# Attention plus adapters on one core: moving half of the first wo splits into the last projection block

**Trace summary.** How to read it: one execution, slowest core, us unless ns; L and a number is a source line. 1 busy time by engine, 2 the same in 40 slices (tenths; PEclk the granted TensorE clock), 3 DMA queues, 4 the chain that set the end, 5 groups by cost and what they waited for, 6 DMA issues and landing times.

```text
span 1435.3 us, 29943 instructions
## 1 busy us (share of the span) xinstructions
PE 1413.3 (98%) x8726; PEld 1247.7 (87%) x8726; DVE 1110.8 (77%) x2418; ACT 974.3 (68%) x2275; POOL 562.4 (39%) x567
## 2 busy tenths in 40 slices
PE   9999999998899999999999999999999999999999
PEld 6888888877799999999988999999998888888886
DVE  6898898859999999999999999999993522214753
ACT  5677777759988888888898888888884322213420
POOL 1677777744444444444443444444440000000000
PEclk9999999999999999999999999999999999999999
DMA  7334344589677777777899999877756343331001
GB/s 263 105 111 143 112 126 144 153 274 280 187 200 210 211 209 211 212 213 209 219 301 241 230 229 231 225 207 211 214 166 139 85 122 103 83 141 51 0 1 59
DMA packets 269726, 245.15 MB, mean 171 GB/s; under 512 B 38210, under 2 KB 237138, under 8 KB 266130
## 3 DMA queue, kind: packets, MB, share of 16 engines
q1 hardware_dynamic: 236946, 145.55, 36.5%
q0 software_dynamic: 30912, 88.45, 21.9%
q10 hardware_dynamic: 1728, 9.44, 1.7%
HBM read 210.33 MB, written 27.26 MB: 166 GB/s over the span
## 4 chain that ended last, share of the span: by engine, by line
PE 88%; DVE 7%; issue 2%; ACT 2%; DMA 1%; SPq 0%; ACTq 0%; POOL 0%; DVEq 0%; POOLq 0%
PE o_ps L808 14%; PE pt_ps L788 7%; PE mm L743 5%; PE mm L747 5%; PE mm L744 5%; PE sc L777 4%; PE sc L779 4%; PE sc L778 4%; PE out_ps L828 4%; PE out_ps L830 4%; PE out_ps L829 4%; PE bank L907 3%; PE bank L903 3%; PE bank L899 3%; PE tn L759 2%
## 5 line engine op out<-in xcount | busy, mean ns | idle before, releaser
L1848 POOL DMA_INDIRECT vc<-in_vcache,vrow x256 | 267.2, 1044 | 382.4 <-PE o_ps L808 323.3
L808 PEld LDWEIGHTS o_ps<-pT,vc 128*128 128x128 f32 x2048 | 267.3, 191 | 22.9 <-ACT pT L1141 2.2
L808 PE MATMUL o_ps<-pT,vc 128*128 128x128 f32 x2048 | 270.5, 275 | 0.6 <-ACT pT L1141 0.6
L1105 ACT ACTIVATE probs<-probs,rows 128x544 f32<-128x544 f32 x256 | 192.0, 750 | 35.7 <-DVE rows L1409 35.7
L1409 DVE CUSTOM_DVE_ANT_0 probs<-sc,mask 128x544 f32<-128x544 f32 x256 | 184.7, 721 | 30.4 <-PE sc L779 29.0
L1141 ACT COPY pT<-pt_ps 128x512 f32<-128x512 f32 x256 | 149.7, 585 | 64.9 <-PE pt_ps L788 64.7
L1438 DVE TENSOR_TENSOR kl<-kc,k_hi 128x544 fp32r<-128x544 f32 x256 | 184.4, 720 | 3.7 <-ACT k_hi L1120 3.7
L777 PE MATMUL sc<-k_hi,q_lo 128*128 128x256 f32 (+1 forms) x512 | 168.2, 328 | 12.8 <-DVE kl L1438 12.4
L1120 ACT CAST k_hi<-kc 128x544 fp32r<-128x544 f32 x256 | 163.1, 637 | 0.0
L743 PE MATMUL mm<-w_hi,xt_lo 128*128 128x512 f32 x384 | 158.0, 412 | 1.6 <-ACT w_hi L1063 1.5
L1827 POOL TENSOR_TENSOR rstd<-var,halfs 128x4 f32<-128x4 f32 x80 | 117.0, 1462 | 97.6 <-DVE var L1368 97.6
(11 more groups left out here) (198 smaller groups left out, 3097.6 us busy)
## 6 DMA issues: line engine op xcount, KB each, us to landing
kc<-in_kcache SPq DMA_DIRECT2D x1024, 64.0 KB
q_d<-stage SPq DMA_DIRECT2D x64, 256.0 KB, 2.4
q<-q_d POOLq DMA_DIRECT2D x64, 256.0 KB
w_raw<-in_wqkv SPq DMA_DIRECT2D x11, 1024.0 KB, 6.0
wo_raw<-in_wo ACTq DMA_DIRECT2D x8, 1024.0 KB, 7.4
w_f<-in_w_gu SPq DMA_DIRECT2D x11, 512.0 KB, 3.8
b_gu<-in_b_gu SPq DMA_DIRECT2D x32, 172.0 KB, 6.0
a_gu_raw<-b_gu SPq DMA_DIRECT2D x10, 512.0 KB, 5.3
```

The costliest lines, as they stand in the source:

```text
L808: last = nc.tensor.matmul(o_ps[:, u % 2, g * P:(g + 1) * P], vc[u % 2][:, c, D * g:D * g + D], pT[:, n % 2, c * P:(c + 1) * P], start=(g = ...
L1105: nc.scalar.activation(probs[:, n % 2, 0:KEYS], probs[:, n % 2, 0:KEYS], ACT.Exp, bias=minv[:, n % 2:n % 2 + 1], scale=-1.0, accum_out=psu ...
L1848: nc.gpsimd.indirect_dma_start(out=vc[u % 2][:, i, :], out_offset=None, in_=t["vcache"], in_offset=bass.IndirectOffsetOnAxis(ap=vrow[:, u, ...
```

**Old kernel.**

- median of 3 runs: 1438.11 us (1436.14 to 1440.64)
- profiled execution: 1437.2 us, span 1435.3 us
- PE busy: 1413.3 us (98%)
- DVE busy: 1110.8 us (77%)
- ACT busy: 974.3 us (68%)
- POOL busy: 562.4 us (39%)
- HBM: 166 GB/s over the span
- granted PE clock: 1.00

**Task.**

```
q, k, v = x @ Wq.T, x @ Wk.T, x @ Wv.T          # heads of D = 128
q, k = rope(rmsnorm(q)), rope(rmsnorm(k))
scores = q . concat(k_cache[block_table], k) * SCALE   # masked: 512 cached + 32 own keys
probs = softmax(scores)
o = probs . concat(v_cache[block_table], v)
x = x + o.reshape(b, s, 32 * 128) @ Wo.T
x = x + mlp(x); x = x + linear2(x); x = x + linear3(x)   # each with LoRA adapters
```

**Change tried.** Groups 1 and 3 of the first half (heads 4 to 7 and 12 to 15) are loaded in pass 89 once all rope work is done, and their heads are split in passes 93 (three), 94 (three) and 95 (two), on ScalarE after `norm_own(0)` in pass 93 and on VectorE after `mask_scores(1)`. Heads 0 to 3 are split at pairs 17 to 20, heads 8 to 11 at pairs 21, 23, 25 and 27; their loads stay at pair 0. In the second half head h is split at pair 138 + 3h // 2, so over pairs 138 to 160. The count that the output waits for follows the new order.

```diff
+EARLY_GROUPS = (1, 3)
+EARLY_WO = [WO_GROUP * j + i for j in EARLY_GROUPS for i in range(WO_GROUP)]
+WO_ORDER = EARLY_WO + [h for h in range(HQH) if h not in EARLY_WO]
+EARLY_PASS = {h: PASSES - 3 + i // 3 for i, h in enumerate(EARLY_WO)}
+
+
+def wo_made(half, h):
+    return HQH + h + 1 if half else WO_ORDER.index(h) + 1
...
 def wo_split_slot(half, h):
-    return TILES * PAIRS * half + h + WO_GROUP + OUT_LAG - PAIRS + 3
+    first = WO_GROUP + OUT_LAG - PAIRS + 3
+    if half == 0 and h in EARLY_WO:
+        return None
+    if half == 0:
+        return h + OUT_LAG - 2 if h < WO_GROUP else 2 * h + 5
+    return TILES * PAIRS + first + 3 * h // 2
...
-                    pe.wait_ge(wo_lo_made, HQH * (s // TILES) + h + 1)
+                    pe.wait_ge(wo_lo_made, wo_made(s // TILES, h))
...
+                if half == 0 and h in EARLY_WO:
+                    act.wait_ge(block_done, PASSES - TILES)
                 act.wait_ge(wo_in[h // WO_GROUP], 16 * (half + 1))
                 nc.scalar.copy(wo_hi[:, h], wo_raw[:, h]).then_inc(wo_hi_made, 1)
...
+                if i == PASSES - 7:
+                    act.wait_ge(roped, ROPED)
+                    for j in EARLY_GROUPS:
+                        load_wo(0, j)
+                for h in EARLY_WO:
+                    if i == EARLY_PASS[h]:
+                        split_wo(0, h)
...
-                        if n == wo_load_slot(half, j):
+                        if n == wo_load_slot(half, j) and (half, j) not in [(0, e) for e in EARLY_GROUPS]:
                             load_wo(half, j)
...
-                dve.wait_ge(wo_hi_made, HQH * half + h + 1)
+                dve.wait_ge(wo_hi_made, wo_made(half, h))
...
+                for h in EARLY_WO:
+                    if i == EARLY_PASS[h]:
+                        split_wo(0, h)
```

**Predicted.** TensorE was taken to set the pace nearly everywhere. Gains of 5.5 and 1.5 us (-7.0) against hand-over losses of 2.4 and 2.5 us (+4.9) gave -2.1 us, from 1438.1 to 1436.0 us, range 1430.5 to 1441.0 us.

**After the run.** Slower: a run takes 0.6% more time than it did.

The changed kernel takes 1447.33 us (median of 5 runs, 1445.25 to 1449.80) against 1438.98 us for the kernel before in the same comparison: 8.35 us or 0.6% slower, ratio 1.006 with a 95% interval of 1.0048 to 1.0072. The profiled execution has a span of 1445.5 us against 1435.3 us, a difference of 10.2 us.

A forecast was written before the change was run, and what follows sets the result against it.

The forecast's parts named there:

- TensorE waits for VectorE in the first pairs: First half of the attention pairs: TensorE waits 9.5 us for low parts of the keys, with VectorE running last.
- it idles only where VectorE also makes low parts of wo: Attention pairs: TensorE has no gap once they carry an output head, and idles only where VectorE also splits wo.
- a split costs ScalarE 0.615 and VectorE 0.684 us: Each split of wo takes ScalarE 0.615 us and VectorE 0.684 us, and neither engine can be bypassed.
- 5.5 us would be won in the first half: First half: eight of sixteen splits leave the stretch where TensorE waits, 8 x 0.684 us of VectorE, 5.5 us gained.
- 1.5 us would be won in the second half: Second half: splits thinned from one per pair to two per three pairs gain 1.5 of 2.8 us of waits.
- the eight splits put off the first pair by 2.4 us: Hand-over: eight copies on ScalarE, 4.0 us in a gap of 1.5 us, start the first pair about 2.4 us later.
- the loads hold back a store by an estimated 2.5 us: Hand-over: with 2 MB loading beside it, the store of values copied at 294.43 us ends 2.5 us later, delaying TensorE.
- The strongest way to the other side: Hand-over: store held back some 7 us, plus 2.4 us for the splits, only 5 us won back; about 1442.5 us.
- Slower by over 0.3%: Whole kernel: the outcome that the change makes it more than 0.3% slower, given a chance of 0.22.

**Why the prediction was wrong.**

**The main cause.** The change made the kernel 8.35 us slower because its two early loads of wo, 2 MB, were issued just ahead of a stretch in which the 16 DMA engines were busy all the time (a DMA share of 1.08 from 300 to 310 us in the kernel before), and stores of 256 KB each, of values and of turned q (q after rope and its transpose), were on the path to the first scores. With these loads alone added to the kernel before, it took 1446.44 instead of 1436.77 us. With the changed kernel's loads left out and its splits kept, it took 1435.58 us.

How the loads cost so much can be read in one view, the traffic of the hand-over, first of the kernel before (296 to 312 us) and then of the changed one (298 to 318 us):

```profile
DMA packets 4762, 5.47 MB, mean 342 GB/s; under 512 B 577, under 2 KB 3476, under 8 KB 4761
...
v_d<-stage SPq DMA_DIRECT2D x4, 256.0 KB, 6.4
...
q_d<-stage SPq DMA_DIRECT2D x2, 256.0 KB, 6.6
```

```profile
DMA packets 4388, 7.03 MB, mean 352 GB/s; under 512 B 538, under 2 KB 3025, under 8 KB 4131
...
wo_raw<-in_wo ACTq DMA_DIRECT2D x2, 1024.0 KB, 10.4
v_d<-stage SPq DMA_DIRECT2D x4, 256.0 KB, 9.6
q_d<-stage SPq DMA_DIRECT2D x3, 256.0 KB, 14.5
```

The rate is nearly the same, 342 and 352 GB/s, so the 2.1 MB of the two loads are 6.0 us of full DMA engines. The stores of v took 9.6 us to land at the median instead of 6.4 us, and those of q 14.5 us instead of 6.6. The page "DMA: Bandwidth & Descriptors" of the Trainium skill, section "Issuing engines are not separate DMA queues", says that DMAs started by different engines run on the same 16 DMA engines and interleave. This trace agrees: the loads went out on ScalarE's queue and held back stores of SyncE's queue. The bytes are not the whole account: ScalarE's waits for stores grew by 9.9 us and not by 6.0, and each load of 1 MB landed after 10.4 us at the median where stores of a quarter of the bytes took up to 15.7. Why the stores fared worse than the loads no run here separates.

**Point by point.**

- That TensorE waits for VectorE in the first pairs: right. That it idles only where VectorE also makes low parts of wo: wrong, and the trace of the kernel before shows it. The first split starts at 344.7 us, and in the 20 us ahead of it, with no split running, TensorE is idle for 2.6 us (first figure after the length is PE busy):

```profile
320.00:330.00 10.00, 8.81 (x66) 8.04 (x67) 9.08 (x23) 8.43 (x22) 4.04 (x4) 1.00 1.05 396
330.00:340.00 10.00, 8.64 (x70) 7.81 (x69) 9.41 (x23) 8.88 (x22) 4.63 (x6) 1.00 1.00 284
```

- That a split costs ScalarE 0.615 and VectorE 0.684 us: right, it stayed so.
- That 5.5 us would be won in the first half: too high. The pairs up to the first addition to y became 3.7 us shorter in the changed kernel and 3.8 us in the one without the loads. The prediction took eight splits at full length. But of the sixteen splits of before only nine lay in pairs 10 to 18, which carry no output head; after, two do. Seven splits at 0.61 us, the distance at which one follows another (two took 1.29 us in the changed kernel), are 4.3 us, near what was measured; the others stood beside output heads, where VectorE had some time to spare. This count is worked out, not tried on its own. TensorE's waits for the low parts of the keys stayed at 7.0 us even where eight splits were gone and no load disturbed, so most of the 9.5 us of before was not the doing of those eight splits.
- That 1.5 us would be won in the second half: too high; the traces show 0.5 us. The spread alone changed the time by 0.3 us, with an interval too wide to tell these two apart.
- That the eight splits put off the first pair by 2.4 us: nearly right, 1.9 us in the kernel without early loads.
- That the loads hold back a store by an estimated 2.5 us: this is the step that failed. The mechanism was named, the size was off by a factor of four, and it was the wrong store. The store it named, that of the values of pass 89, took about 6.8 us to land instead of 5.8, and ScalarE waited 2.57 us for it instead of 1.91. The next store, of turned q, was issued at 300.28 us and took 15.74 us, and ScalarE waited 9.42 us for it. In all its waits for stores rose from 2.6 to 12.5 us, and the stretch from pass 88 to the first pair was 9.6 us longer than in the kernel without the loads (34.8 against 25.2 us). The prediction followed one store, while all stores take turns in four buffers, so that ScalarE can wait for several of them in a row; and it did not draw from a DMA share of 1.08 that each added MB takes its full time, about 3 us by an estimate from 352 GB/s, as the least to count for the stores behind it.
- The granted clock was not counted at all. TensorE had idled 7.3 us, and the chain of the changed kernel then shows, in order of time (start, us; sc is a score matmul, mm one of the projection):

```profile
318.69 0.58 PE sc L792
...
320.17 0.24 PE sc L794
320.41 0.43 PE mm L758
...
323.33 0.23 PE mm L759
```

  Six score matmuls took 1.72 us, where the kernel before needed 0.98 us (304.03 to 305.01). Six projection matmuls came at 0.43 instead of 0.23 us, 1.2 us more, and a seventh cost 0.1 us. Together that is some 2.1 of the 9.6 us, and with TensorE's wait of 7.3 us nearly all of it. The page "TensorE: Matmul & The Clock Gate" of the Trainium skill, section "What's actually happening", says that the gate goes by how busy TensorE has been of late, between 1.2 and 2.4 GHz; by that rule a long wait costs more than its length, and the trace agrees (granted 1.00, then 0.57 and 0.50, then 1.00 again).

Put together, the prediction had 7.0 us won, 2.4 us lost to the splits and 2.5 us to the loads, 2.1 us faster in all. The traces have 4.3 us won (3.8 and 0.5), 1.9 us lost to the splits and 9.6 us to the loads with the clock: 7.2 us slower, against 8.35 us between the medians. Even with the loads left out the kernel was only 1.2 us faster.

The strongest way to the other side that the prediction gave had the right mechanism: a store held back for the whole time of the loads, some 7 us, and 5 us won, which made 1442.5 us, 4.4 us slower. That is half of the measured 8.35 us, and above the upper end of the stated range, 1441.0 us. With 4.2 us won instead of 5 and the clock's 2.1 us added it would have been 1445.4 us. Slower by over 0.3% had been given a chance of 0.22.

**What to carry to other kernels.**

Before a load is moved earlier, read the DMA share of the place it goes to and ask who waits for small transfers there. At a share near 1, count at least its bytes over the measured rate for what is waited for last, here 2.1 MB at 352 GB/s or 6.0 us; the waits that were measured grew by more, 9.9 us. A hand-over between phases was a bad place for it, since stores of the old phase and first loads of the new one meet in it. Engines' idle time counts for the work that is moved and not for the transfers that it needs first. Then ask for how long TensorE will stand still: here 7.3 us of waiting cost some 2.1 us more at the lower clock. Whether the same loads would do less harm elsewhere, as from 312 to 314 us, where the DMA share of the kernel before was 0.39, was not tried.

**What was not expected of the hardware.**

- Issuing a store held SyncE's queue for 6.24 us in the changed kernel and 3.64 us in the one with only the loads added, against a median of 0.33 us, so later transfers of that queue also started late. The DMA engines were just as busy in the kernel before (a share of 1.06 to 1.09 from 300 to 310 us), and there no issue of a store took over 0.56 us.
- With 1 MB loaded early ScalarE waited 7.4 us for stores and with 2 MB 12.5 us, and the time went up by 6.2 and 9.5 us against the kernel without early loads: the first MB cost more than the second.
- An idle stretch of 2.5 us of TensorE went with a second fall of the granted clock to 0.50 in the kernel with 1 MB loaded early, and with none in the kernel without early loads, where the clock stayed at 1.00.
- The extra wait moved between stores: 9.42 us at one copy in the changed kernel, 8.13 and 3.94 us at two others when the loads were added to the kernel before.
